# Two cores of a batch: tokens split 1280 to 768 instead of alternately, and left keys of the retention folded into a state

**Profile.** One profiled execution on the slowest core, in us unless ns is written; L12 is line 12 of the kernel. 1 busy time (PEld: TensorE's weight loads), 2 busy tenths in 40 slices (PEclk: granted clock), 3 DMA queues, 4 the chain that ended last, 5 costly groups with the idle time before them and its releaser, 6 DMA issues.

```text
span 2217.0 us, 29737 instructions; the slowest of 8 cores (2187.3 to 2217.0 us)
## 1 busy us (share of the span) xinstructions
PE 2034.9 (92%) x10290; PEld 986.9 (45%) x10290; DVE 1062.1 (48%) x1742; ACT 754.7 (34%) x1126; POOL 182.3 (8%) x315
## 2 busy tenths in 40 slices
PE   5788989869999999999999999999998689999997
PEld 2433434434444444444444444444443244555554
DVE  5536765456335641544331778777868823000110
ACT  2323320323324331436642444444445423111000
POOL 0000000000000000001100000000010111111222
PEclk9999999989999999999999999999999999999998
DMA  9577562445624533315742436354415599999996
GB/s 226 180 99 155 133 143 83 88 89 129 212 60 103 132 67 67 69 36 111 154 109 53 103 79 142 77 114 105 88 32 102 108 176 171 172 171 170 166 165 117
DMA packets 136698, 263.83 MB, mean 119 GB/s; under 512 B 17632, under 2 KB 77280, under 8 KB 134368
## 3 DMA queue, kind: packets, MB, share of 16 engines
q0 software_dynamic: 43536, 151.28, 41.2%
q1 hardware_dynamic: 90944, 110.57, 17.0%
q10 hardware_dynamic: 2064, 0.01, 0.1%
HBM read 370.97 MB, written 34.48 MB: 183 GB/s over the span
## 4 chain that ended last, share of the span: by engine, by line
PE 77%; DVE 8%; DMA 5%; issue 4%; ACT 4%; DVEq 0%; POOL 0%; SPq 0%; POOLq 0%; ACTq 0%
PE pB L207 17%; PE pM L207 16%; PE pA L207 14%; PE pM L1543 3%; PE pB L1512 3%; PE pB L1543 3%; PE pA L1543 3%; PE pA L1512 2%; PE pM L1512 2%; DMA xt<-xp 1%; DMA tab<-tab 1%; PE S L663 1%; PE pA L1174 1%; ACT L194 1%; PE pY L1264 1%
## 5 line engine op out<-in xcount | busy, mean ns | idle before, releaser
L207 PE MATMUL pA<-xn,wr 128*128 128x512 bf16 x832 | 190.6, 383 | 5.4 <-DVE t L194 5.1
L207 PE MATMUL pB<-xn,wr 128*128 128x512 bf16 x816 | 190.7, 388 | 2.7 <-DVE t L194 2.6
L207 PE MATMUL pM<-vw,xn 128*128 128x512 bf16 x816 | 186.7, 382 | 0.0
L194 DVE TENSOR_TENSOR S<-S,cb 128x832 f32<-128x832 f32 x128 | 131.2, 1028 | 91.3 <-PE S L1226 91.2
L194 ACT ACTIVATE er<-S 128x832 bf16<-128x832 f32 x128 | 110.6, 864 | 157.4 <-DVE S L194 157.1
L207 PE MATMUL pB<-vw,xn 128*128 128x512 bf16 x688 | 157.7, 383 | 0.0
L207 PE MATMUL pA<-vw,xn 128*128 128x512 bf16 x544 | 125.6, 385 | 6.7 <-DMA vw<-rv 6.7
L207 PEld LDWEIGHTS pA<-xn,wr 128*128 128x128 bf16 x832 | 81.0, 99 | 103.6 <-issue 13.5
L207 PEld LDWEIGHTS pB<-xn,wr 128*128 128x128 bf16 x816 | 80.6, 100 | 101.6 <-issue 15.2
L207 PEld LDWEIGHTS pM<-vw,xn 128*128 128x128 bf16 x816 | 80.1, 99 | 94.9 <-issue 3.6
L194 DVE TENSOR_TENSOR acc<-acc,er 128x832 f32<-128x832 f32 x112 | 114.9, 1026 | 12.4 <-DVE er L194 0.9
(11 more groups left out here) (297 smaller groups left out, 3273.4 us busy)
## 6 DMA issues: line engine op xcount, KB each, us to landing
wb<-f POOLq DMA_DIRECT2D x128, 512.0 KB, 35.2
tab<-tab SPq DMA_DIRECT2D x96, 256.0 KB, 4.1
xt<-xp SPq DMA_DIRECT2D x16, 1024.0 KB, 8.5
vw<-rv POOLq DMA_DIRECT2D x16, 512.0 KB, 9.5
wr<-rq POOLq DMA_DIRECT2D x16, 512.0 KB, 7.2
wr<-rk POOLq DMA_DIRECT2D x16, 512.0 KB, 5.8
rx<-xp SPq DMA_DIRECT2D x16, 512.0 KB, 6.7
wr<-rg POOLq DMA_DIRECT2D x16, 512.0 KB, 6.0
```

What stands on the lines that cost most here:

```text
L194: return self.done(e, f(*args, **kw))
L207: inst = self.nc.tensor.matmul(self.pb[k][:, :], lhs(ct), rhs(ct), start=(ct == 0), stop=(ct == CT - 1))
```

**Starting point.**

| | before |
|---|---|
| median of 3 runs | 2217.53 us |
| profiled execution | 2218.56 us |
| its span, slowest core | 2217.0 us |
| spans of the 8 cores | 2187.3 to 2217.0 us |
| PE / DVE / ACT / POOL busy | 92% / 48% / 34% / 8% |
| HBM read | 370.97 MB |

**Computes.**

```
xn = layernorm(x)                                        # no scale
# retention, 16 heads of 128
q, k, v = split(xn @ w_qkv);  q, k = xpos(q), xpos(k)
y = (q k^T * 128**-0.5 * decay[h]**(t-s) for s <= t) v
s = (silu(xn @ w_g) * groupnorm(y)) @ w_proj
# routed layer: argmax of 3 logits per token
out0 = xn + bias
out1 = xn + xn @ w_down.T @ w_up.T
out2 = transformer(xn)   # LN, causal attention over ALL tokens, wo, LN, gelu FFN of 8192
out  = x + s * silu(where(d == 0, out0, where(d == 1, out1, out2)))
```

**Modification.** The cores of a batch get contiguous shares: the first owns tokens 0 to 1279 and sees only these (10 tiles of keys), the second owns 1280 to 2047 and sees all 16 tiles. Both bodies are in the program; each core reads a flag and branches to its own. The transformer's width becomes 464 on the first and 288 on the second core. In the retention, decay is folded into q and k, so keys left of a query chunk enter through a sum k v^T: the keys are transposed (`ret_kturn`), multiplied with v into 128x128 states (`ret_state`), and one matmul per state serves a whole chunk; scores are computed for the diagonal blocks only. The weight rings get other buffers, and the first slots of the last ring open earlier.

```diff
-PAIRS = [(0, j) for j in range(4)] + [(1, j) for j in range(8)]
-SL = 416
-NPASS = 3
+class Share:
...
+        self.pairs = [(c, q // P + d, P * d, w - P * d) for c, (q, w) in enumerate(qc)
+                      for d in range(0, w // P, 2)]
+FIRST = Share("a", 10, 0, 10, 464, [(0, 512), (512, 512), (1024, 256)],
+              [(0, 512), (512, 512), (1024, 256)], [(0, 4), (4, 8)], [0, 1, 2], dict(
...
+SECOND = Share("b", 16, 10, 6, 288, [(0, 512), (512, 512), (1024, 512), (1536, 512)],
+               [(1280, 512), (1792, 256)], [(0, 10), (10, 14)], [1, 2], dict(
...
+            half = nc.values_load(self.halfs[0:1, 0:1],
...
+            with nc.If(half < 1):
+                self.run(FIRST)
...
+            with nc.Else():
+                self.run(SECOND)
...
+    def ret_kturn(self, h):
+        n = self.g.parts[1][1]
...
+        for t in range(n):
+            ins = self.nc.tensor.transpose(out[:, t * P:(t + 1) * P], kk[:, t * P:(t + 1) * P],
+                                           self.eye)
...
+    def ret_state(self, h):
...
+        for r, (lo, hi) in enumerate(self.g.parts):
+            for t in range(lo, hi):
+                ins = self.nc.tensor.matmul(self.pb[k][:, r * P:(r + 1) * P],
+                                            self.kt[:, t * P:(t + 1) * P], self.v[:, t, hc],
+                                            start=(t == lo), stop=(t == hi - 1))
...
     def ret_score(self, h, p):
-        c, j = PAIRS[p]
...
+        c, j, skip, w = g.pairs[p]
...
     def ret_av(self, h, p):
...
+        if skip == 0:
+            self.wait("pe", self.free["Y"], self.t_st)
+            q = self.qq[h % 2][:, col - g.base:col - g.base + wc]
+            for r in range(g.seen[c]):
+                self.st_used = self.done("pe", self.nc.tensor.matmul(
+                    Y[:, 0:wc], self.st[:, r * P:(r + 1) * P], q, start=(r == 0), stop=False))
...
         if h == 12:
-            self.big.open([0, 1], [self.t_yz, *self.y_stored()])
             self.slots_s()
+            self.big_open(1, self.t_yz, *self.y_stored())
         if h == 13:
-            self.big.open([2, 3, 4], [self.fv_used[2, i] for i in (7, 15)])
+            self.big_open(2, self.fv_used[2, g.kt - 1])
         if h == 15:
             self.wo_buffers()
-            self.big.open(range(5, 24), [self.t_qb[15], self.t_kb[15, 3]])
...
+            self.big_open(3, self.t_qb[15], self.t_kb[15, len(g.kc) - 1])
```

More of the change, by code:

```diff
@@ L56, in xpos_tables, with const_block @@
     gk = np.exp(-t[:, None] * lg[None, :])
[L57 to L64, removed]
+    out = np.zeros((H, 6, P, 2, W), np.float32)
+    chunks = [(c, gq) for c in s.qc] + [(c, gk) for c in s.kc]
+    for k, ((col, w), g) in enumerate(chunks):
+        tk = slice(col, col + w)
+        out[:, k, :, 0, :w] = (cos[tk] * g[tk]).T.reshape(H, P, w)
+        out[:, k, :, 1, :w] = (sin[tk] * g[tk]).T.reshape(H, P, w)
     return out.reshape(H, 6, P, 2 * W).astype(BFDT)
-def const_block(half):
+def const_block():
     eye = np.eye(P, dtype=np.float32)
@@ L225, in gap, with flush @@
         for f in late:
+            f()
+    def flush(self):
+        due, self.pend = self.pend, []
+        for f in due:
             f()
@@ new lines, in build @@
+        self.mv = small("mv", [P, 16, 2], F32, 128)
+        self.rstd = small("rstd", [P, 16], F32, 64)
+        self.rcol = small("rcol", [P, 16], F32, 64)
+        self.bst = [small(f"bst{i}", [P, 24], F32, 96) for i in range(2)]
+        self.epsc = small("epsc", [P, 4], F32, 16)
+        self.km = small("km", [P, 2, 4], F32, 32)
+        self.kmx = small("kmx", [P, 2], F32, 8)
+        self.lg2 = small("lg2", [P, 2, 3, 10], F32, 240)
+        self.msk = small("msk", [P, 3, 10], F32, 120)
+        self.m2b = small("m2b", [P, 11], BF16, 22)
@@ L290, in build, with emit @@
         self.S = [nc.alloc_psum_tensor(f"S{i}", [P, 2, W], F32) for i in range(2)]
+        block = self.es.enter_context(nc.Block())
+        def emit(_engine):
+            t_half = self.dma("sp", "half", self.halfs[:, :], self.half)
+            self.t_x0 = self.dma("sp", "xt0", self.xt0[:, :], self.xp[0:P, :])
+            self.t_cb = self.dma("sp", "cblk", self.cblk[:, :], self.cb_d)
+            for k, v in enumerate([EPS, TINY, LN2_53, 0.0]):
+                m = nc.gpsimd.memset(self.epsc[:, k:k + 1], v)
+            self.t_eps = self.done("pool", m)
+            self.c_eps, self.c_tiny, self.c_ln = (self.epsc[:, k:k + 1] for k in range(3))
+            for e in self.eng:
+                self.wait(e, t_half)
+            half = nc.values_load(self.halfs[0:1, 0:1],
+                                  skip_runtime_bounds_check_because="set by the layout")
+            count = dict(self.count)
+            met = {e: dict(m) for e, m in self.met.items()}
+            with nc.If(half < 1):
+                self.run(FIRST)
+            self.count = {n: count.get(n, 0) for n in self.count}
+            self.met = met
+            with nc.Else():
+                self.run(SECOND)
+            nc.end_all_ifs()
@@ L306, in build @@
         plan.append(("rg15", self.wd["rg"][15]))
[L307 to L328, removed]
+        self.ring = Ring(self, "wr", "wr", s.m["wr"], plan)
+        self.phase0()
+        for h in range(H):
+            self.ret_step(h)
+            if h in (3, 7, 11):
+                self.ret_vburst(h // 4 + 1)
+        self.proj()
+        self.transformer(0)
+        self.stored()
+        with nc.If(self.n2 > s.sl):
+            for r in range(1, s.npass):
+                self.again(r)
+                self.transformer(r)
+                self.stored()
+        nc.end_all_ifs()
     def stored(self):
-        self.wait("sp", *[(s, self.count[s.name]) for s in self.dsem.values()])
+        self.wait("sp", *[(s, self.count[s.name]) for s in self.dsem.values()
+                          if self.count[s.name] > 0])
     def meet(self):
@@ L411, in phase0 @@
         load(2)
-        Q = lambda c: (lambda: self.ret_q(0, c))
-        K = lambda k: (lambda: self.ret_k(0, k))
-        V = lambda n: (lambda: self.ret_v(0, order[n], "act"))
-        more = {9: [Q(0)], 10: [K(0)], 12: [K(1)], 15: [Q(1)]}
+        more = sorted([((c + w) // P - 1, 0, lambda k=k: self.ret_k(0, k))
+                       for k, (c, w) in enumerate(g.kc)] +
+                      [((c + w) // P - 1, 1, lambda k=k: self.ret_q(0, k))
+                       for k, (c, w) in enumerate(g.qc)], key=lambda a: a[:2])
+        V = lambda n: (lambda: self.ret_v(0, n, "act"))
         stats(0)
-        for n in range(16):
+        for n in range(kt):
             finish(n)
-            if n + 3 < 16:
+            if n + 3 < kt:
                 load(n + 3)
@@ L434, in phase0 @@
                 self.gap(V(n - 1))
-            for g in more.get(n, []):
-                self.gap(g)
-        self.ring.open(range(2, 5), t_x[15])
+            if n >= 6 and more[0][0] <= n - 1:
+                self.gap(more.pop(0)[2])
+        self.ring.open(range(2, len(g.m["wr"])), t_x[kt - 1])
         self.t_p0 = [*xfree, *kfree]
         self.router_buffers()
-        a, q = self.bst[0], self.bst[1]
-        t1 = self.op("dve", "ts", a[:, 0:16], self.mv[:, :, 1], EPS, None, op0=ALU.add)
@@ L455, in phase0 @@
+        c2 = self.op("dve", "copy", self.v5[:, 0:on, 3], own, toks=(t5, c1))
+        c3 = self.op("dve", "copy", self.hif[:, 0:on], self.v5[:, 0:on, 3], toks=(c2,))
+        self.t_v5 = self.op("dve", "tt", self.v5[:, 0:on, 4], own, self.hif[:, 0:on],
                             op=ALU.subtract, toks=(c3,))
-        for g in (V(15), K(2), K(3)):
-            self.gap(g)
+        for f in [V(kt - 1)] + [a[2] for a in more]:
+            self.gap(f)
     def ret_buffers(self):
-        at = self.at
@@ new lines, in ret_buffers @@
+        self.tab = [at(f"tab{i}", [P, 2, W], BF16, m["tab"] + 2 * i) for i in range(6)]
+        self.qkb = [at(f"qkb{i}", [P, W], BF16, m["qkb"] + i) for i in range(4)]
+        self.swt = [at(f"swt{i}", [P, W], BF16, m["swt"] + i) for i in range(2)]
+        self.qq = [at(f"qq{i}", [P, g.no], BF16, m["qq"] + i * g.no / 512) for i in range(2)]
+        self.kk = [at(f"kk{i}", [P, g.nk], BF16, m["kk"] + i * g.nk / 512) for i in range(2)]
+        self.kt = at("kt", [P, g.parts[1][1] * P], BF16, m["kt"])
@@ new lines, in ret_buffers @@
+        self.st = at("st", [P, 2 * P], BF16, m["st"])
+        self.sc = [at(f"sc{i}", [P, 2, W], BF16, m["sc"] + 2 * i) for i in range(4)]
+        self.yb = [at(f"yb{i}", [P, W], BF16, m["yb"] + i) for i in range(nq)]
+        self.t1 = [at(f"t1{i}", [P, W], F32, m["t1"] + 2 * i) for i in range(nq)]
+        self.sq = at("sq", [P, W], BF16, m["sq"])
+        self.rs = at("rs", [P, W], F32, m["rs"])
+        self.sil = [at(f"sil{i}", [P, W], BF16, m["sil"] + i) for i in range(nq)]
+        self.og = at("og", [P, H, g.no], BF16, m["og"])
@@ L636, in h_silu, with h_step @@
```

(147 more changed lines are left out.)

1038 lines of the change are left out of this document (529 added, 509 removed).

**Estimate beforehand.** The slowest core decides, by TensorE columns or weight loads, whichever is larger. Second core: 1394 + 18 + 120 to 145 idle gives 1545, plus 413 loading and 15 end, about 1970 us; likeliest 1965, range 1890 to 2040.

**Effect.** New time over old: 0.9358, so faster.

| | before | after |
|---|---|---|
| median | 2217.77 us | 2076.14 us |
| ratio (95% interval) | | 0.9358 (0.9329 to 0.9387) |
| profiled execution | 2218.56 us | 2070.35 us |
| spans, first cores (own 1280 tokens) | 2187.3 to 2217.0 us, all cores | 2060.0 to 2068.4 us |
| spans, second cores (own 768) | | 2004.7 to 2012.0 us |

What follows compares the result with a forecast made beforehand.

Steps and rivals of the forecast that it cites:

- The direction: Whole kernel: fewer TensorE columns make it faster, chance 0.94; 0.02 within 2%, 0.04 slower.
- The slowest core: Whole kernel: the core with 768 tokens ends last at about 1970 us, the one with 1280 at about 1895.
- The second core's mechanism: Feed-forward on the 768-token core: from 1545 us, 135 weight tiles at 3.06 us take 413, plus 15 to end.
- The step that failed: TensorE on the 1280-token core: idle time of 140 to 170 us, where the kernel before had 182.
- The busy time: TensorE on the 1280-token core: 7,760 matmuls at 0.223 us, 1730 us, plus 11 for short matmuls.
- A small term: Short matmuls on the 1280-token core: 128-column transposes and state products, 256 at 0.097 us, put at 11 us.
- The rival: Transformer: a core routes more tokens than width 464 or 288 holds and repeats it, about 2950 us; chance of slower 0.04.
- my 1895: End of the 1280-token core: 1730 us of columns, 11 of short matmuls, 140 to 170 idle.

**Why the prediction was wrong.**

The direction was right, and why: TensorE has fewer columns to compute. The size was not: forecast were 1965 us, with a range of 1890 to 2040, measured 2076.14.

**The slowest core.** I took the core with 768 tokens for the slowest (1970 us), held up by its weight loads, and that with 1280 tokens for done at 1895 us. Measured were 2004.7 to 2012.0 and 2060.0 to 2068.4 us. The second core's mechanism was right: from its first feed-forward load to its end I had 413 us for 135 weight tiles at the DMA's rate plus 15 for the end, 428 us; it took 430.1 at a DMA share of 1.02. Only its start came late, at 1576 and not 1545 us: up to there TensorE was busy for 1416 us (forecast 1412) but idle for 160 (forecast 120 to 145).

**The step that failed** is the idle time of TensorE on the first core, put at 140 to 170 us beside the 182 of the kernel before. On core 0, where every matmul is recorded, it was 268.5 us (2061.6 - 1793.1), 113 us above the middle of that range. I carried idle time over like a property of the kernel; here it depended on how far apart a value and its user stand in TensorE's queue, and the change shortened the TensorE work that lay between. The busy time missed as well, 1793 for 1741 us: matmuls behind waits ran at the lower clock, and 33 of these 52 us went when the order was changed (1760.4 us on core 2, which then has every matmul recorded). Together 113 + 52 = 165 us, the miss of this core (2061.6 for 1895). Of the 113 us too many of idle time 37 went when the order was changed (231.3 us idle on core 2); the rest was not traced to a cause. A small term was off in the working too: 256 short matmuls at 0.097 us are 25 us, not 11; 80 transposes took 6.1 us, so 256 of them some 20, too little to matter.

**Where.** The retention of the first core gave back the gain. Counted in the trace it has 3,933 matmuls of 512 columns before and 3,140 after, worth 177 us at 0.223 us; it fell by 66 on the slowest core (1012.6 to 946.8 us), to 937.4 on core 0. In heads 8 to 10 a head even became longer, 42.4 to 47.9 us, with fewer columns (some 155 matmuls of 512 for 178), while in heads 13 and 14, which have no low-rank rows (VectorE's sums of bias and low-rank term for the tokens that skip the transformer), it fell from 37.8 and 39.1 to 37.4 us.

**The main cause, shown:** the order in which the first body issues its side work in the gaps between projections. Most value products stand one gap behind their scores, where before two further scores lay between; the low-rank rows of ten tiles are issued in bursts of three and two calls that hold all three PSUM banks in which the projections also collect their results; the group norm's steps follow one gap apart. With scores issued earlier, rows one call per gap and behind the attention work, and norm steps later, all operations kept, the first cores end at 1986 to 1997 instead of 2060 to 2068 us and the kernel takes 2009.8 us; heads 8 to 10 take 40.1 to 40.5 us. That is some 70 of the first core's 165 us and 66 of the kernel's 111; the second core then sets the time, as forecast. The second body, which keeps two gaps or more between scores and their use, shows no such waits: for masked scores a first core's TensorE waited 63 us, a second core's not at all.

**What it is not.** DVE's amount of work: it is busy for 490 of the retention's 937 us, and the same work fits into 868 with the order changed. But leaving the low-rank rows out takes 80 us from this stretch on the mean of the first cores, and 26 us from that of the kernel before: side work that long TensorE stretches had covered cost more than twice as much for a tile in the open. Nor are TensorE's columns free there: four extra matmuls to each sixteen made a head 4 to 6 us longer, of 6.5 added.

**What the parts gave.** With the state undone and the split kept the kernel takes 2121.56 us (ratio 0.9566): the split gives about two thirds of the gain. A second core then sets the time, and against the kernel before it gains in attention (624.5 to 575.8 us) and behind it (462.6 to 407.9), with fewer columns of its own, while its retention takes 1032.7 for 1012.6 us. The first core's attention fell further (to 465.3 us with the whole change: keys and values of ten tiles, not sixteen). The state gives the rest, on the second core: its retention falls by 116 to 124 us with it, and the first core becomes the slowest.

**The clock.** In a first core's retention the same 4,089 matmuls are busy for 754.0 us at a mean granted clock of 0.94 after the change (core 0), and for 723.4 us at 0.97 with the order changed (core 2). The timeline of core 2 after the change shows matmuls behind a wait:

```profile
605.88 0.38 PE L816 MATMUL pY<-a_sc,a_v 128*128 128x512 bf16 x1 [4.09 <-DVE a_og L247]
...
606.72 5.06 PE L260 MATMUL pB<-a_xn,a_wr 128*128 128x512 bf16 x16
...
612.00 3.62 PE L260 MATMUL pM<-a_xn,a_wr 128*128 128x512 bf16 x16
```

After a wait of 4.09 us the next 16 matmuls take 5.06 us, the 16 behind them 3.62: at first at 1.2 GHz, then at 2.4. The Trainium skill, "TensorE: Matmul & The Clock Gate", section "HAM oscillation — how this bites in real kernels", describes a loop in which each wait for a load between groups of matmuls puts the array back to the lower clock, so that every next group starts slow. The wait here is for DVE and not for a load; for this one the trace agrees, with these two numbers.

**The rival.** Neither core repeated the transformer for tokens that did not fit; the 2950 us did not come.

**Open.** After the reordering the first core still lies some 95 us above my 1895: on core 2 TensorE is idle for 231 us and busy for 1760, where I had 155 and 1741. Of this idle time 145 us lie in the retention (125 in the kernel before) and 47 in attention (21 before). The waits for masked exponentials in attention are part of it, 27.0 us after the change and 14.0 before:

```profile
PE pY L1431 <- DVE a_er L247: 27.0, 18, 10.0
```

```profile
PE pY L1264 <- DVE er L194: 14.0, 12, 2.3
```

That was read, not tested; what sets the rest stays open.

**What to carry to other kernels.**

When a change takes work from the engine that sets the pace, count what that work was covering: list, per loop step, the distance between each value and its user on the in-order queue, and the PSUM banks held at a time. Idle time could not be carried over from the profile before: 182 us became 268. And test orders together as well as one by one: here three changes alone gave 7, 15 and 27 us on the mean of the first cores and all together 75. In one of them the trace showed the next wait in the queue taking the place of the one removed.

**What the hardware showed beyond that.**

In the feed-forward part the weight loads run at 171 to 175 GB/s on cores that all load, and faster when the first cores have issued their last load. The figure counts what lands as bf16; the source is float32, and the profile of core 2 accordingly has 371.87 MB read from HBM where the DMA moved 267.39 MB. With the state undone, core 0, of the same batch, issues its last load at 1988.7 us, and the other first cores within 6 us of that; core 1:

```profile
1900.00:1980.00 80.00, 55.53 (x426) 39.75 (x427) 3.48 (x9) 6.76 (x14) 13.73 (x27) 1.00 1.04 173
1995.00:2035.00 40.00, 32.07 (x251) 23.31 (x252) 3.69 (x8) 1.77 (x4) 10.92 (x18) 1.00 1.06 202
```

173 GB/s becomes 202 with a DMA share of 1.04 and 1.06, while core 0 falls from 166 to 67: here a full share did not mean that the engines were the limit. The Trainium skill, "HBM Reference", section "Specifications (TRN2)", gives a core about 358 GB/s when both cores of a pair stream and about 425 alone. As an estimate, at twice the landed rate, core 1 reads 346 and 404 GB/s here; the trace agrees in kind. No stretch shows core 1 with the other core silent, and as all first cores stop together, it is not shown which of them made room.
